# One mask product per head, untouched row maxima, delayed GpSimd splits and fewer warming products in a transformer block

**Trace summary.** One profiled execution on the slowest core, in us unless ns is written; L12 is line 12 of the kernel. 1 busy time (PEld: TensorE's weight loads), 2 busy tenths in 40 slices (PEclk: granted clock), 3 DMA queues, 4 the chain that ended last, 5 costly groups with the idle time before them and its releaser, 6 DMA issues.

```text
span 153.4 us, 1974 instructions; the slowest of 8 cores (148.4 to 153.4 us)
## 1 busy us (share of the span) xinstructions
PE 139.3 (91%) x696; PEld 92.4 (60%) x696; DVE 76.9 (50%) x193; ACT 54.1 (35%) x120; POOL 56.8 (37%) x66
## 2 busy tenths in 40 slices
PE   3799969999999999875999999999985999999992
PEld 1365646764666555423666774546432889999882
DVE  6883694333313012475438694350126279676562
ACT  3033212231232421102211434455420585777730
POOL 5845960111071750059999940000004100014330
PEclk9999855555555555899555555555579689999999
DMA  3779423000000012000400000000000000000001
GB/s 60 174 201 297 171 103 137 0 0 2 0 2 0 0 33 108 0 0 0 139 0 0 4 0 0 0 0 0 0 4 0 0 0 0 6 0 0 0 0 34
DMA packets 3049, 5.66 MB, mean 37 GB/s; under 512 B 592, under 2 KB 1888, under 8 KB 3040
## 3 DMA queue, kind: packets, MB, share of 16 engines
q1 hardware_dynamic: 2896, 5.48, 11.8%
q10 hardware_dynamic: 144, 0.07, 0.2%
HBM read 5.41 MB, written 0.13 MB: 36 GB/s over the span
## 4 chain that ended last, share of the span: by engine, by line
PE 47%; issue 20%; POOL 16%; DVE 10%; ACT 3%; DMA 2%; POOLq 1%; SPq 0%; DVEq 0%; ACTq 0%
POOL W_low L304 8%; PE bank L982 7%; POOL W_high L301 6%; PE bank L1025 6%; PE bank L836 4%; PE bank L869 4%; PE bank L834 3%; PE bank L760 3%; PE bank L904 3%; DMA cols<-in_cols 2%; PE bank L837 2%; PE bank L835 2%; DVE shift_cols L611 1%; POOL rstd L296 1%; PE bank L872 1%
## 5 line engine op out<-in xcount | busy, mean ns | idle before, releaser
L596 DVE TENSOR_REDUCE neg_max<-bank 128x3 f32<-128x384 f32 (+1 forms) x32 | 19.7, 624 | 30.9 <-PE bank L837 19.1
L760 PE MATMUL bank<-mask_qk,ident_bf 128*128 128x512 bf16 (+3 forms) x70 | 24.6, 434 | 2.5 <-POOL mask_kq L290 2.5
L422 ACT ACTIVATE probs<-bank 128x384 f32<-128x384 f32 (+1 forms) x32 | 16.9, 543 | 28.1 <-PE bank L870 15.8
L304 POOL TENSOR_TENSOR W_low<-W,W_high 128x1024 fp32r<-128x1024 f32 x8 | 18.8, 2351 | 0.6
L296 POOL TENSOR_TENSOR rstd<-var_eps,minus_half 128x2 f32<-128x2 f32 x4 | 2.8, 708 | 39.1 <-DVE var_eps L517 39.1
L301 POOL TENSOR_TENSOR W_high<-W,one 128x1024 fp32r<-128x1024 f32 x8 | 15.1, 1893 | 3.7 <-DMA W<-in_experts 3.7
L476 ACT ACTIVATE probs<-bank,cols 128x256 f32<-128x256 f32 x32 | 13.3, 465 | 5.4 <-PE bank L982 5.4
L760 PEld LDWEIGHTS bank<-mask_qk,ident_bf 128*128 128x128 bf16 x70 | 7.8, 113 | 12.2 <-issue 5.8
L703 DVE TENSOR_TENSOR k_stack<-probs,q_stack 128x512 fp32r<-128x512 f32 x16 | 11.7, 737 | 5.5 <-ACT q_stack L483 5.3
L334 POOL TENSOR_SCALAR_AFFINE_SELECT probs<-probs 128x256 f32<-128x256 f32 x12 | 4.6, 407 | 23.2 <-ACT probs L422 23.2
L617 DVE RECIPROCAL y_inv<-bank 128x8 f32<-128x8 f32 x8 | 1.6, 205 | 21.3 <-PE bank L917 21.3
(11 more groups left out here) (189 smaller groups left out, 294.9 us busy)
## 6 DMA issues: line engine op xcount, KB each, us to landing
W<-in_experts SPq DMA_DIRECT2D x8, 512.0 KB, 5.2
wmod<-in_L_wmod SPq DMA_DIRECT2D x1, 256.0 KB, 4.5
w_in<-in_w_in SPq DMA_DIRECT2D x1, 192.0 KB, 4.1
w_in<-in_L_ffn_w_qkv SPq DMA_DIRECT2D x1, 192.0 KB, 6.3
rows_bc<-in_rows SPq DMA_DIRECT2D x1, 132.0 KB, 5.2
x_in<-in_x SPq DMA_DIRECT2D x1, 128.0 KB, 2.5
wmod<-in_L_wmod SPq DMA_DIRECT2D x1, 128.0 KB, 3.4
w_out<-in_L_attn_Wo SPq DMA_DIRECT2D x1, 64.0 KB, 4.2
```

What stands on the lines that cost most here:

```text
L304: pool.tensor_tensor(W_parts[1][:, e, :], W[:, e % W_RING, :], W_parts[0][:, e, :], ALU.subtract).then_inc(w_low, 1)
L422: act.activation(p[:, 0:width], col_bank[n % 2][:, 0:width], ACT.Exp, scale=SCALE).then_inc(cols_free, 1)
L596: dve.tensor_reduce(neg_max[L][:, n // GH, 0:blocks, n % GH], src, AX.X, ALU.max, negate=True).then_inc(rows_free, 1)
L760: pe.matmul(ps[:, 0:P * m], ident_bf[:, :], mask_qk[:, None, :].to_broadcast([P, m, P]), start=True, stop=True)
```

**Old kernel.**

- median of 3 runs: 154.75 us (153.86 to 154.76)
- profiled execution: span of its slowest core, core 4: 153.4 us
- spans of its eight cores: 148.4 to 153.4 us
- busy: TensorE, VectorE, ScalarE, GpSimd: 139.3, 76.9, 54.1, 56.8 us
- granted clock, mean of core 4, and of the dies' medians: 0.711; 0.754 and 0.762

**Task.**

```python
# x: (8, 256, 128); 16 heads of 8; 8 experts of width 512
mod = (silu(c) @ wmod).reshape(8, 6, 1, -1)
sa, ca, ga, sb, cb, gb = ...
h = layernorm(x) * (1 + ca) + sa
x = x + ga * attn(h, Wq, bq, Wk, bk, Wv, bv, Wo, bo)      # causal: att = where(tril, att, -inf)
h = layernorm(x) * (1 + cb) + sb
x = x + gb * ffn(h)
# ffn(f): f2 = f + attn2(layernorm(f) * ln1_g + ln1_b) @ w_o + b_o    (no mask)
#         h3 = layernorm(f2) * ln2_g + ln2_b; top 2 of 8 gates, softmax of the two
#         moe = sum_e weight_e * (relu(h3 @ W1[e] + b1[e]) @ W2[e] + b2[e]); return f2 + moe
# attention: softmax(q @ k.T * 8**-0.5) @ v, per head
```

**Patch.** Five things change. In L = 0 a head gets one 256-column mask product over both diagonal blocks ahead of its score products, in place of one 128-column mask product behind each (rows always, columns where TensorE masks). Row maxima go un-negated into an fp32 tile `peak`; ScalarE writes their negated, rounded copies into `shift_cols`, and TensorE adds two fp32 transposing products per group that bring in the rest, while the shift moves behind the step's column scores. GpSimd's memsets and weight splits wait for the normalisations. Normalising is one instruction per tile, and the placement copies move from VectorE to ScalarE. The warming products inside the steps (`KEEP`) are gone, and the opening ones read a zeroed tile of their own.

```diff
-KEEP = [[0, 0, 0, 0, 0, 0, 0, 0, 1, 0, 1, 1, 3, 0, 1, 0],
-        [4, 4, 4, 4, 3, 3, 3, 3, 0, 3, 3, 0, 1, 0, 3, 0]]
+KEEP = [[0] * HEADS,
+        [0] * HEADS]
...
@@ gpsimd
-            for n in range(2):
-                pool.memset(shift_cols[n][:, :, :, :].bitcast(F32), 0.0).then_inc(consts, 1)
+            clear_values(0)
             rstd_of(0)
+            pool.wait_ge(norm_done, NT)
+            for n in range(2):
+                pool.memset(peak[n][:, :, :, :], 0.0).then_inc(shift_zeroed, 1)
+                pool.memset(shift_cols[n][:, :, :, :].bitcast(F32), 0.0).then_inc(shift_zeroed, 1)
+            clear_values(1)
...
             rstd_of(1)
             rstd_of(2)
+            pool.wait_ge(norm_done, 2 * NT)
             pool.wait_ge(f_done, NT)
@@ scalar: at the start
+            for name in COPIES_OF:
...
+                act.activation(o, i, ACT.Copy).then_inc(placed, 1)
+            act.activation(ident_r[:, :], ident[:, :], ACT.Copy).then_inc(ident_rounded, 1)
...
+            def shift_split(L, g):
+                act.wait_ge(rows_free, 2 * (L * HEADS + GH * g + GH))
+                if L * GROUPS + g >= 2:
+                    act.wait_ge(shift_full, L * GROUPS + g - 1)
+                act.activation(shift_cols[g % 2][:, :, :, SHIFT_HI:SHIFT_LO + 1],
+                               peak[g % 2][:, :, :, SHIFT_LO:SHIFT_LO + 1].to_broadcast([P, NT, GH, 2]), ACT.Copy,
+                               scale=-1.0).then_inc(shift_rounded, 1)
...
+                    for h in SECOND_AT.get(n, ()):
+                        exps(L, h)
+                    if n in SPLIT_AT:
+                        shift_split(L, SPLIT_AT[n])
                     if n in SHIFTED_AT:
                         shift_out(L, SHIFTED_AT[n])
-                    for h in SECOND_AT.get(n, ()):
-                        exps(L, h)
@@ vector
+            dve.memset(warm[:, :], 0.0).then_inc(warm_zeroed, 1)
...
             def normalize(n, src):
+                dve.wait_ge(aggr_done, n * NT + NT)
+                dve.wait_ge(rstd_done, n + 1)
                 for t in range(NT):
-                    dve.tensor_scalar(xc[n][:, t, :], src[:, t, :], mean_var[:, n, t, 0:1], None, ALU.subtract).then_inc(centred, 1)
-                dve.wait_ge(rstd_done, n + 1)
-                dve.wait_ge(centred, (n + 1) * NT)
-                for t in range(NT):
-                    dve.tensor_scalar(xn[n][:, t, :], xc[n][:, t, :], rstd[:, n, t:t + 1], None, ALU.mult).then_inc(norm_done, 1)
+                    dve.tensor_scalar(xn[n][:, t, :], src[:, t, :], mean_var[:, n, t, 0:1], rstd[:, n, t:t + 1],
+                                      ALU.subtract, ALU.mult).then_inc(norm_done, 1)
...
             def row_max(L, n):
...
-                dve.tensor_reduce(neg_max[L][:, n // GH, 0:blocks, n % GH], src, AX.X, ALU.max, negate=True).then_inc(rows_free, 1)
-            def split_max(L, g):
...
+                src, to = row_bank[n % 2], peak[g % 2][:, :, c, SHIFT_LO:SHIFT_LO + 1]
                 if L == 0:
+                    dve.tensor_reduce(to[:, 0, :], src[:, 0:P], AX.X, ALU.max).then_inc(rows_free, 1)
+                    dve.tensor_reduce(to[:, 1, :], src[:, P:3 * P], AX.X, ALU.max).then_inc(rows_free, 1)
+                else:
+                    dve.tensor_reduce(to[:, :, 0], src[:, :].rearrange("p (t k) -> p t k", t=NT), AX.X, ALU.max).then_inc(rows_free, 2)
@@ tensor
-            pe.wait_ge(consts, EARLY_CONSTS)
+            pe.wait_ge(warm_zeroed, 1)
             keep_clock(CLOCK[0])
...
+            def over_diagonals(ps):
+                return ps[:, 0:3 * P].rearrange("p (a k) -> p a k", a=3)[:, 0:3:2, :]
@@ scores_rows, L == 0
-                    pe.matmul(ps[:, 0:P], q[:, 0:P], k[:, 0:P], start=True, stop=True, tile_position=at)
-                    pe.matmul(ps[:, 0:P], ident_bf[:, :], mask_qk[:, :], start=False, stop=True, skip_group_check=True)
-                    pe.matmul(ps[:, P:3 * P], q[:, P:T], k[:, :], start=True, stop=True, tile_position=at)
-                    ins = pe.matmul(ps[:, 2 * P:3 * P], ident_bf[:, :], mask_qk[:, :], start=False, stop=True, skip_group_check=True)
+                    pe.matmul(over_diagonals(ps), ident_bf[:, :], mask_qk[:, None, :].to_broadcast([P, NT, P]), start=True, stop=True)
+                    pe.matmul(ps[:, 0:P], q[:, 0:P], k[:, 0:P], start=False, stop=True, tile_position=at, skip_group_check=True)
+                    ins = pe.matmul(ps[:, P:3 * P], q[:, P:T], k[:, :], start=False, stop=True, tile_position=at, skip_group_check=True)
@@ shift_queries
                 pe.matmul(turn_bank[:, 0:T], ident_r[:, :], q_stack[L][:, g, :], start=True, stop=True)
-                pe.wait_ge(shift_lo, L * GROUPS + g + 1)
+                pe.wait_ge(shift_rounded, L * GROUPS + g + 1)
                 for t in range(NT):
-                    ins = pe.matmul(turn_bank[:, P * t:P * (t + 1)], shift_cols[g % 2][:, t, :, :].rearrange("p c w -> p (c w)"),
-                                    ident_r[:, :], start=False, stop=True, skip_group_check=True)
+                    pe.matmul(turn_bank[:, P * t:P * (t + 1)], shift_cols[g % 2][:, t, :, :].rearrange("p c w -> p (c w)"),
+                              ident_r[:, :], start=False, stop=True, skip_group_check=True)
+                    ins = pe.matmul(turn_bank[:, P * t:P * (t + 1)], peak[g % 2][:, t, :, :].rearrange("p c w -> p (c w)"),
+                                    ident[:, :], start=False, stop=True, skip_group_check=True)
@@ attention, step n
-                    if n in SHIFTED_AT:
-                        shift_queries(L, SHIFTED_AT[n])
                     for h in SECOND_AT.get(n, ()):
...
                         scores_cols(L, h)
+                    if n in SHIFTED_AT:
+                        shift_queries(L, SHIFTED_AT[n])
```

More of the change, by code:

```diff
@@ L94, in build @@
         ident_bf = sb("ident_bf", [P, P], BF16)
+        warm = sb("warm", [P, P], BF16)
         mask_qk = sb("mask_qk", [P, P], BF16)
@@ L123, in build @@
         rstd = sb("rstd", [P, 4, NT])
-        xc = {n: sb(f"xc{n}", [P, NT, C]) for n in (0, 2, 3)}
         xn = {n: sb(f"xn{n}", [P, NT, C]) for n in (0, 2, 3)}
@@ L140, in build @@
         q_shift = [sb(f"q_shift{L}", [P, GROUPS, T], F32R) for L in range(2)]
-        neg_max = [sb(f"neg_max{L}", [P, GROUPS, 3, GH]) for L in range(2)]
+        peak = [sb(f"peak{n}", [P, NT, GH, 32]) for n in range(2)]
         shift_cols = [sb(f"shift_cols{n}", [P, NT, GH, 32], F32R) for n in range(2)]
@@ L201, in build @@
         pool_setup, consts = sem("pool_setup"), sem("consts")
-        zeroed, placed = sem("zeroed"), sem("placed")
+        zeroed, placed, ident_rounded = sem("zeroed"), sem("placed"), sem("ident_rounded")
         silu_exp, silu_step, silu_done = sem("silu_exp"), sem("silu_step"), sem("silu_done")
@@ L212, in build @@
         q_placed, k_placed, q_stacked, k_stacked = sem("q_placed"), sem("k_placed"), sem("q_stacked"), sem("k_stacked")
-        rows_full, rows_free, max_min = sem("rows_full"), sem("rows_free"), sem("max_min")
-        shift_hi, shift_lo = sem("shift_hi"), sem("shift_lo")
+        rows_full, rows_free = sem("rows_full"), sem("rows_free")
+        warm_zeroed, shift_zeroed, shift_rounded = sem("warm_zeroed"), sem("shift_zeroed"), sem("shift_rounded")
         shift_full, shift_done = sem("shift_full"), sem("shift_done")
@@ L252, in build @@
         LATE = 16 * len(late)
-        CONSTS, EARLY_CONSTS = 9, 4
+        CONSTS, EARLY_CONSTS = 6, 4
         block = ctx.enter_context(nc.Block())
@@ L311, in accumulate, with clear_values @@
                 pool.tensor_tensor(moe[:, :], weighted[:, 0, :] if e == 1 else moe[:, :], weighted[:, e, :], ALU.add).then_inc(acc_done, 1)
-            for n in range(2):
-                pool.memset(shift_cols[n][:, :, :, :].bitcast(F32), 0.0).then_inc(consts, 1)
-            rstd_of(0)
-            for L in range(2):
+            def clear_values(L):
                 pool.memset(v_pad[L][:, :, :, :], 0.0).then_inc(v_zeroed, 1)
@@ L320, in _ @@
                 pool.memset(v_pad[L][:, :, :, HD:HD + 1], 1.0).then_inc(v_padded, 1)
+            clear_values(0)
+            rstd_of(0)
+            pool.wait_ge(norm_done, NT)
[3 more added lines that the diff above has]
+            clear_values(1)
             pool.memset(ew_parts[:, :, :].bitcast(F32), 0.0).then_inc(ew_done, 1)
@@ L382, in _ @@
             act.activation(silu_e[:, :], cols[:, C_COL:C_COL + 1], ACT.Exp, scale=-1.0).then_inc(silu_exp, 1)
+            act.wait_ge(zeroed, len(COPIES_OF))
+            act.wait_ge(pool_setup, 2)
+            for name in COPIES_OF:
+                o = copies_of(name, place[name][:, :, :])
+                i = ident[:, :].rearrange("p (h d) -> p h d", d=HD)[:, :, None, :].to_broadcast(list(o.shape))
+                act.activation(o, i, ACT.Copy).then_inc(placed, 1)
+            act.activation(ident_r[:, :], ident[:, :], ACT.Copy).then_inc(ident_rounded, 1)
             def hT_out(L):
```

(53 more changed lines are left out.)

**After the run.** The kernel now needs 8.0% less time.

| | before | after |
|---|---|---|
| median | 154.75 us (153.86 to 155.92, 4 runs) | 142.58 us (142.24 to 142.65, 4 runs) |
| ratio to before | | 0.9203, 95% interval 0.9142 to 0.9264 |
| profiled execution, time | not recorded | 142.65 us |
| its slowest core's span | 153.4 us (core 4) | 140.9 us (core 7) |
| spans of its cores | 148.4 to 153.4 us | 136.0 to 140.9 us |

A forecast was written before the change was run, and what follows sets the result against it. TensorE was taken to limit the first attention from about 22 us, at the lower clock. Savings of 16.2 us less 7.8 us added gave 8.4 us net, 154.75 to 146.4; forecast 146.5 us, range 142 to 151.

The forecast's parts named there:

- the mask's saving: First attention: one 256-column mask product per head saves 0.39 us for twelve heads (half for first four), four column-masked heads again; 7.1 us.
- Warming products inside the steps: Removing seven warming units in the first attention saves 1.2 us, 38 in the second 3.5 us.
- The fp32 products of the maxima: Two added fp32 products of 128 columns per group, eight groups, cost 0.85 us each group, 6.8 us on TensorE's path.
- The second normalisation: Second normalisation: 2.58 us beside GpSimd's work should become about 0.6, saving 2.0 us.
- The wait of the first shift: The first shift's products began 1.37 us late behind the split of the maxima; that goes, 1.4 us saved.
- the opening: Kernel start: fused normalisation, placement copies on ScalarE and earlier warming save about 1.0 us.
- the new waits: Last group of each layer: the later shift makes it wait for ScalarE, 0.5 us each, 1.0 us added.
- The strongest way to the slower side: Whole kernel: 7.8 us costs in full, clock falls earlier, rises later, leaving 5.4 of 16.2 us savings: 157 us; slower 0.04.

**Why the prediction was right in its direction and short in its size.**

The forecast was 146.5 us with a range of 142 to 151; 142.58 was measured. The direction and the range held, but the gain was 12.2 us where 8.4 had been summed, and 142.58 lies only 0.6 us inside the range. That it held is in part luck, as terms that were missed pointed both ways: the mask brought more, and the last stage, which was in no term, took 1.9 us back. The main cause of the measured gain is the mask's new form in the first attention. With it alone the old kernel went from 154.10 to 144.87 us, and with it alone undone the new kernel took 153.74 us, 1.001 times the old one.

- **The step that failed: the mask's saving, put at 7.1 us** (its own terms, 0.39 us for eighteen heads, give 7.0). It came to 9.2 us of medians, 10.4 by the ratio, alone in the old kernel, and to 11.2 taken out of the new one, 9.9 of it on cores with the same clock. The sum took 0.39 us per head, out of the row scores alone (and out of the four masked column scores). A whole step, row scores with their masks and another head's column scores, fell from 1.96 to 1.04 us, by 0.92; a step that followed directly on the one before had taken 1.56 and gained 0.52. The row scores with their masks gave 0.42, from 1.34 to 0.92, near the forecast, and the mask product took the 0.33 us of the estimate. Two things had been left out. The column scores' first product also stood behind a mask product; the column scores went from 0.62 to 0.45 us. And with the mask ahead of the row scores, row and column scores became neighbours on different 32-row strips and ran at once, starting at 28.65 and 28.66 us. With the column scores forced onto the row scores' strip, the step took 1.37 us and the kernel 145.35: 0.33 us per step and 2.8 us in all are overlap. So the switch behind a mask was priced rightly where it was seen, and it was not looked for in the column scores. The Trainium skill, page "TensorEngine Tiling (Array Packing)", Key Properties, says that switching the tiling mode drains TensorE. The old trace agrees as far as it goes: a 32-row product of 128 columns took 0.40 us behind a 128-row warming product and an equal one 0.21 behind another 32-row product; in the new kernel it took 0.40 behind the mask product.
- **Warming products inside the steps, put at 4.7 us.** Put back, they cost 1.8 us of the medians, with runs that scatter from 142.81 to 147.28. In the second attention, cores at the lower level throughout took 46.8 us with them and 43.4 to 43.6 without, 3.4 us against 3.5 forecast; in the first, nothing is seen against 1.2. The medians show less because the clock dipped less often in the last stage of that kernel (see below).
- **The fp32 products of the maxima, put at 6.8 us.** Left out, they make the kernel 8.0 us faster by medians and 7.0 by stages. A group's shift held TensorE for 1.66 us where the old one had held it for 0.81 (40.91 to 41.72 us), 0.85 more, as priced. The term held, and it is by far the largest cost of the change.
- **The second normalisation, put at 2.0 us.** It fell from 2.58 to 0.60 us. This is owed to GpSimd's wait and not to the fusing: with GpSimd's two waits away it took 2.51 us and the kernel 145.94, 3.4 us slower. Part of these 3.4 us comes with a clock that fell on more cores early in the first attention, and within about 5 us of the normalisation's start in the second stage. The Trainium skill, page "GPSIMD Engine Reference", Specifications, says that GpSimd shares SBUF interfaces with VectorE and contends with some of its instructions; the two durations agree.
- **The wait of the first shift, 1.4 us, the opening, 1.0, and the new waits, 1.0.** The opening gave 0.7. In the chain of the new kernel the first shift's products follow each other, so that wait of 1.4 us is gone. The last group's shift of the first attention is waited for, about 1.1 us where 0.5 was put, from the new kernel's chain that ended last:

```profile
40.29 0.36 issue
40.65 0.22 ACT shift_cols L431
...
42.60 0.39 ACT q_shift L437
```

- **Not in the sum: the last stage got 1.9 us longer.** The last normalisation has no GpSimd wait, and the fused instruction cannot start before `rstd`. These lines are from the new kernel's timeline, and then from the same stretch of core 7 before the change:

```profile
104.77 0.72 POOL L372 TENSOR_TENSOR xf_gb<-xf,mod 128x256 f32<-128x256 f32 x1
104.91 1.46 DVE L552 TENSOR_SCALAR xn<-xf,mean_var,rstd 128x128 f32<-128x128 f32 x2 [0.89 <-POOL rstd L296]
...
106.43 1.09 PE L786 MATMUL bank<-ident,xn 128*128 128x128 f32 x4 [2.19 <-DVE xn L552]
```

```profile
116.21 0.47 DVE L522 TENSOR_SCALAR xc<-xf,mean_var 128x128 f32<-128x128 f32 x2
...
117.12 0.93 DVE L526 TENSOR_SCALAR xn<-xc,rstd 128x128 f32<-128x128 f32 x2 [0.43 <-POOL rstd L296]
...
118.11 0.66 PE L774 MATMUL bank<-ident,xn 128*128 128x128 f32 x4 [1.58 <-DVE xn L526]
```

The old kernel centred the tiles while GpSimd computed `rstd`, and TensorE then waited 1.58 us; now it waits 2.19. That is 0.6 us. Behind the longer wait the granted clock fell on this core, by the new kernel's stretches (us from the start; length; busy time and instructions of TensorE, its loads, VectorE, ScalarE, GpSimd; granted clock):

```profile
104.10:106.40 2.30, 0.14 (x2) 0.00 (x0) 1.46 (x2) 0.00 (x0) 2.11 (x3) 1.00 0.00 0
106.40:108.20 1.80, 1.77 (x8) 1.43 (x9) 0.61 (x2) 0.57 (x1) 0.00 (x0) 0.53 0.00 0
108.20:111.00 2.80, 2.80 (x19) 2.80 (x19) 0.54 (x2) 1.71 (x4) 0.00 (x0) 0.69 0.00 0
```

On that core before the change the clock stayed at 1.00 from 117.4 to 122.0 us. All six kernels with the fused normalisation have 36.3 to 36.9 us in this stage, and both with the old one 35.0 to 35.1. The cores part the two costs. Where the clock did not dip, the stage took 35.0 to 35.2 us with the old normalisation and 35.7 to 36.0 with the fused one (one core, with 37.8, apart): the fusing itself costs 0.7 us. The dip costs another 1.1 us with either, 36.2 to 36.3 and mostly 36.7 to 37.1. It came on seven cores of the new kernel and on one of the old. The longer wait does not decide it: the eighth core of the new kernel waited the same 2.19 us, had no dip and took 35.78, and the old kernel's slowest core waited 1.59 us and had one. Over all kernels it came on 30 of 48 cores with the long wait and on 3 of 16 with the short, so the wait may make it more frequent; that was not tried alone.

The strongest way to the slower side was a clock that falls earlier and rises later, for 157 us. In the first attention the opposite came: the granted clock of the median core rose from 0.61 to 0.665. In the second stage it fell from 0.665 to 0.61, so there a part of that way did come about, too little to turn the result.

**What to carry to other kernels.**

When small products on different 32-row strips follow each other, look at what stands between them: a full-height product there costs its own columns, a slower start of the next product, and the overlap of the neighbours. Price a moved instruction by both of its new neighbours, over a whole period of the loop, and not only within the lines that the diff changes. Compare a stage between cores on which the clock fell at the same time; here that moved the mask's saving from 11.6 to 9.9 us. Before fusing two VectorE instructions, check whether the first of them was running free in the shadow of a wait, and what GpSimd does beside the fused one.

**What the runs showed of the hardware that had not been expected.**

- Row and column scores on different strips started 0.01 us apart though a third product stands between them in the program. The overlap gave 0.33 us per step at the lower clock.
- With warming products inside the steps of the new kernel, some cores kept the clock at its higher level through an attention and ended at 126.3 and 130.8 us, beside others of the same execution at 140 to 143. Every core of the other kernels fell to the lower level in both attentions. What decides it was not found.
- In the last stage the clock dipped for some 3 us on some cores and not on others of the same execution, at the price of 1.1 us, though they had waited equally long for the same normalisation.
- A VectorE normalisation of two 128x128 fp32 tiles took 0.60 us alone, 1.46 us beside GpSimd's short sums and 2.51 us beside its weight splits.
